# A new order for GpSimd, and one later slot for VectorE, inside a small attention with routing

### What does this kernel compute?

```python
def _attention(x, Wq, bq, Wk, bk, Wv, bv, Wo, bo):
    ...
    scores = jnp.einsum('bqhd,bkhd->bhqk', q, k) / math.sqrt(dh)
    attn = jax.nn.softmax(scores, axis=-1)
    out = jnp.einsum('bhqk,bkhd->bqhd', attn, v).reshape(b, s, d)
    return out @ Wo + bo

x = x + _layernorm(_attention(x, Wq, bq, Wk, bk, Wv, bv, Wo, bo), ln1_g, ln1_b)
probs = jax.nn.softmax(xt @ gate_w + gate_b, axis=-1)
top_v, top_i = jax.lax.top_k(probs, K)
```

### What was edited?

In a step GpSimd did: split of maxima (m+1), split of queries and keys (m+4), row transfers, power (m-2), shift of the rows by the bias, gain, sum and copy. Now it does: split of maxima, row transfers (those that stood one step earlier), shift of the rows, split of queries and keys, power, gain, sum, copy. Behind the last sequence (m >= 32) shift, power and sum stand ahead of the transfers. The loop has one step more. VectorE normalises one slot later, in (3,0).

```diff
+                def shift(b):
+                    tiles = row[:, 2 * b:2 * b + 2, 0:D]
+                    nc.gpsimd.tensor_tensor(tiles, tiles, over(b1[:], 2, 1), ALU.add).then_inc(x_shifted, 1)
+
                 def join(b):
                     tiles = row[:, 2 * b:2 * b + 2, 0:D]
-                    nc.gpsimd.tensor_tensor(tiles, tiles, over(b1[:], 2, 1), ALU.add).then_inc(x_shifted, 1)
                     pool.wait_ge(normed, b + 1)
...
-                for m in range(N + 12):
+                for m in range(N + 13):
                     j = m % 4
                     if exists(m + 1):
                         split_max(m + 1, (j + 1) % 4)
+                    c, quarter = (m - 1) // 4 - 2, (m - 1) % 4
+                    if m >= N and exists(m - 2):
+                        shift(m - 2)
+                        power(m - 2)
+                        join(m - 2)
+                    if 0 <= c < PARTS:
+                        if quarter == 0:
+                            label(c, 0)
+                            pool.wait_ge(routed, c + 1)
+                        if quarter == 2:
+                            label(c, 1)
+                        scatter(c, quarter // 2, quarter % 2)
+                    if m < N and exists(m - 2):
+                        shift(m - 2)
                     if exists(m + 4):
                         split(m + 4, j)
-                    c = m // 4 - 2
-                    if 0 <= c < PARTS:
-                        if j == 0:
-                            label(c, 0)
-                            pool.wait_ge(routed, c + 1)
-                        if j == 2:
-                            label(c, 1)
-                        scatter(c, j // 2, j % 2)
-                    if exists(m - 2):
+                    if m < N and exists(m - 2):
                         power(m - 2)
                         join(m - 2)
...
-                            if (g, k) == (2, 3) and exists(m - 2):
+                            if (g, k) == (3, 0) and exists(m - 2):
                                 normalise(m - 2)
```

### What did one profiled run look like?

One profiled execution on the slowest core, in us unless ns is written; L12 is line 12 of the kernel. 1 busy time (PEld: TensorE's weight loads), 2 busy tenths in 40 slices (PEclk: granted clock), 3 DMA queues, 4 the chain that ended last, 5 costly groups with the idle time before them and its releaser, 6 DMA issues. The chain is left out here.

```text
span 2819.4 us, 56983 instructions
## 1 busy us (share of the span) xinstructions
PE 2284.0 (81%) x17560; PEld 1664.8 (59%) x17560; DVE 1837.7 (65%) x6227; ACT 1308.3 (46%) x3833; POOL 1186.7 (42%) x1514
## 2 busy tenths in 40 slices
PE   3889325998888879880899999999999998899820
PEld 3489312554444445440677777777777776788820
DVE  6567564775555555643777777777777776555547
ACT  1133221654434343440566666666666665454423
POOL 2746521333434343445334343343433433455544
PEclk9999655987666676675999999999999999999965
DMA  6268344543333333302000000000000000677673
GB/s 130 69 195 243 114 134 46 57 51 46 41 44 42 43 43 43 42 17 88 7 5 4 4 6 4 4 4 4 4 6 4 4 2 4 199 208 207 204 202 94
DMA packets 165834, 188.16 MB, mean 67 GB/s; under 512 B 17968, under 2 KB 131760, under 8 KB 165296
## 3 DMA queue, kind: packets, MB, share of 16 engines
q1 hardware_dynamic: 152368, 159.10, 26.9%
q0 software_dynamic: 13312, 27.49, 2.8%
HBM read 116.26 MB, written 46.43 MB: 58 GB/s over the span
## 5 line engine op out<-in xcount | busy, mean ns | idle before, releaser
L1821 POOL TENSOR_TENSOR a_prob<-a_prob,a_rec 128x256 f32<-128x256 f32 (+1 forms) x512 | 413.0, 826 | 629.4 <-DVE a_rec L1922 629.4
L1842 ACT ACTIVATE a_prob<-a_prob,a_nmax 128x128 f32<-128x128 f32 (+1 forms) x1024 | 452.7, 444 | 283.1 <-DVE a_nmax L1909 283.1
L1249 ACT ACTIVATE f_prob<-f_ps_t 128x512 f32<-128x512 f32 x512 | 300.8, 600 | 428.2 <-PE f_ps_t L1543 427.3
L1337 DVE TENSOR_REDUCE f_nmax<-f_ps_s 128x2 f32<-128x512 f32 x512 | 346.1, 687 | 188.8 <-PE f_ps_s L1534 184.1
L1534 PE MATMUL f_ps_s<-f_ks,f_qs 65*128 65x256 bf16 x1024 | 251.1, 336 | 107.9 <-DVE f_nmax L1337 96.3
L1909 DVE CUSTOM_DVE_ANT_0 a_prob<-a_ps_s,a_future 128x128 f32<-128x128 f32 (+1 forms) x1024 | 304.2, 353 | 12.4 <-issue 1.9
L677 POOL DMA_INDIRECT scratch_outs<-y,places x224 | 226.3, 1010 | 85.8 <-issue 84.6
L1543 PE MATMUL f_ps_t<-f_qs,f_ks 68*128 68x256 bf16 x1024 | 240.5, 324 | 7.9 <-DMA f_qs<-f_mT 6.7
L2002 PE MATMUL a_ps_t<-ident,a_prob 128*128 128x128 f32 x1536 | 233.6, 282 | 7.2 <-ACT a_probT L1851 4.5
L1990 PE MATMUL a_ps_s<-a_kT,a_qT 64*128 64x128 f32 (+1 forms) x2048 | 237.3, 350 | 0.0
L577 PE MATMUL a_ps_q<-a_slab_hi,a_w_hi 128*128 128x256 f32 x512 | 167.3, 327 | 64.7 <-DVE a_slab_lo L1938 49.8
(11 more groups left out here) (281 smaller groups left out, 4954.9 us busy)
## 6 DMA issues: line engine op xcount, KB each, us to landing
w<-in_w SPq DMA_DIRECT2D x112, 578.0 KB, 3.9
xr<-scratch_rows SPq DMA_DIRECT2D x112, 130.0 KB, 2.2
f_qs<-f_parts SPq DMA_DIRECT2D x192, 64.0 KB
f_ks<-f_parts SPq DMA_DIRECT2D x192, 64.0 KB
scratch_xnT<-xnT_b SPq DMA_DIRECT2D x16, 256.0 KB, 2.0
scratch_x_rows<-x SPq DMA_DIRECT2D x4, 1024.0 KB, 5.5
f_slab<-scratch_xnT SPq DMA_DIRECT2D x32, 128.0 KB, 2.1
a_slab<-scratch_xnT SPq DMA_DIRECT2D x32, 128.0 KB, 2.1
```

The lines of the kernel that those rows point to most:

```text
L1249: nc.scalar.activation(prob[g % 2][:, k, :], ps_t[h % 2][:], ACT.Exp).then_inc(exp_done, 1)
L1337: nc.vector.tensor_reduce(nmax[j % 2][:, :, h], ps_s[h % 2][:].rearrange("p (r k) -> p r k", r=2), AX_X, ALU.max, negate=True).then_inc(ma ...
L1821: last = nc.gpsimd.tensor_tensor(cols, cols, over(rec[p % 2][:, q, :], (q + 1) * P, 2), ALU.mult)
L1842: last = nc.scalar.activation(prob[p % 4][:, h, cols], prob[p % 4][:, h, cols], ACT.Exp, bias=nmax[p % 2][:, q, h:h + 1], scale=-1.0, accu ...
```

### How fast was the old version?

| what | value |
|---|---|
| median of 3 runs | 2815.29 us |
| profiled execution, its own time | 2821.17 us |
| its span | 2819.4 us |
| TensorE, VectorE, ScalarE, GpSimd busy | 81%, 65%, 46%, 42% |
| mean granted TensorE clock, whole span | 0.855 |
| starts of the normalising pair of VectorE before the first row transfer | 577.25, 594.30, 611.21 us |
| starts of the transfer of the maxima (SyncE L1102), later steps | 879.60, 906.72, 934.69 us |

### What happened to the run time?

The edit saved 6.3% of the run time.

The changed kernel took 2639.7 us (median of 4 runs, 2613.12 to 2647.41) against 2814.81 us before; the ratio is 0.9368, with a 95% interval of 0.9297 to 0.9438. Its profiled execution took 2635.49 us, with a span of 2633.7 us and a mean granted clock of 0.905 (before: 0.855). Medians are of all executions of a kernel; the ratios leave out the few executions that came over 1.5% above the fastest of the same kernel.

A forecast was written before the change was run, and what follows sets the result against it. The prediction took some 22 steps to be bound by GpSimd's late power, stalling VectorE and TensorE and halving the clock. Of a 240 us floor gain it expected 165 us, at about 20.5 us a step: 2650 us, range 2585 to 2730.

The forecast's parts named there:

- What bound the kernel: From step 8, some 22 steps of about 28 us: power some 5 us late behind four row transfers; VectorE idle 4.73 us.
- the wait costs more than its idle time: Behind the stall, granted clock goes from 1.00 to 0.50 for about 14 us or longer; without it a step took 17.05 us.
- GpSimd's work fits in a 17 us step: GpSimd's maxima, transfers, shift, split and power take about 12 us against a slot at 12.8 us; the stall should be gone.
- the mean step: In the 22 steps: about 20.5 us each, 165 us less in all, above a floor of 17.05 us a step.
- The mechanism behind the caution: At full clock the maxima's transfer queues behind query and key stacks, once holding TensorE 1.57 us; row transfers now run beside them.
- The end: The step added at the end of the loop costs next to nothing.
- The way to slower: Clock stays at 0.50 with TensorE fully busy, about 29.3 us a step: 2844 us; chance of slower 0.04.

### Why was the prediction right, and where a term of it was off?

The forecast was 2650 us (2585 to 2730); 2639.7 us was measured.

The words used here: the row transfers are the indirect DMAs that GpSimd issues, four in a step; the power is GpSimd's power -0.5 of the norm's variance; VectorE's normalising pair needs it; the maxima are those of the scores, which TensorE needs from VectorE. The 22 steps are those between the normalising of sequence 5 and that of sequence 27.

**What bound the kernel.** The prediction said that the power came some 5 us late because four row transfers stood in front of it, that VectorE and behind it TensorE waited for it, and that this set the length of some 22 steps. That held, and it is the main cause. In those steps TensorE waited 78.2 us for the maxima before and 5.0 us after. With only GpSimd's order changed and VectorE's slot left alone, the kernel took 0.9297 of the time before (the whole change: 0.9368). With the transfers kept at the end of the step but behind the power, and VectorE's later slot, it took 0.9306, so moving them to the start of the step is not the cause. With the change in place and the power made late by 5 us of idle work on GpSimd, the kernel took 2760.7 us, which brings back 121 of the 175 us that the change had gained. The 22 steps of its profiled execution, one of its slower ones, took 566.3 us, against 405.0 in the changed kernel and 610.5 before.

**That the wait costs more than its idle time.** It held, and is the larger part. Over those 22 steps TensorE's idle time fell by 62.5 us and its busy time, for the same matmuls, by 143.0 us, while the mean granted clock rose from 0.69 to 0.96. With the power made 5 us late again, 20.9 us more idle time came with 140.4 us more busy time at 0.69; with the power 2.5 us late, 9.9 us came with 41.5 us at 0.86. The prediction has the clock fall behind the wait; in the trace it often fell within it. At 914.33 us the clock fell, and the idle time of TensorE that had begun at 910.46 us ended at 915.77. A page of the Trainium skill, "TensorE: Matmul & The Clock Gate" (HAM oscillation — how this bites in real kernels), tells of a loop in which a wait in every round puts the array back to half clock each time; the kernel before is such a loop, with a wait for another engine in the place of one for data. The trace agrees as far as that the clock fell 18 times in its 22 steps, so not once in every step; three of these times it stayed at 0.50 for 44 us, longer than a step.

**That GpSimd's work fits in a 17 us step.** The prediction counted about 12 us of GpSimd's work up to the power, against a slot of VectorE at 12.8 us. Its terms (0.8, 5.1, 0.7, 3.5 and 1.0) add up to 11.1, so 0.9 us of the 12 stand in no term. It held: in the 22 steps the power ended 0.9 to 1.7 us ahead of VectorE's pair. The later slot was not needed for it: with the new order and the old slot VectorE waited 0.3 us at most. Moving the slot alone left a wait of 3.5 us on average and a ratio of 0.9851.

**The term that was mis-sized: the mean step.** The prediction took a fall of the clock in every second or third step, at 6 to 7 us, and one or two stretches that stay low, for 20.5 us a step and 165 us in all. Measured were 18.41 us a step and 205.5 us. In the 22 steps the clock fell 4 times (near 752, 827, 905 and 947 us) and not 7 to 11 times, and never stayed low for a whole step. The four steps with a fall took 22.2 to 23.5 us and the other 18 took 17.4 us on average, so a fall cost some 5.3 us and not 6 to 7. The mechanism behind the caution came true in part: TensorE now waits for the transfer of the maxima 8 times, 10.6 us in all (before, in the same 22 steps, once for 1.6 us), and two of the falls follow such waits of 2.3 us. The timeline of the changed kernel around 905 us:

```profile
904.83 0.39 PE L1552 MATMUL f_ps_t<-f_qs,f_ks 68*128 68x256 bf16 x2 [2.28 <-DMA f_qs<-f_mT]
...
905.50 0.59 PE L1552 MATMUL f_ps_t<-f_qs,f_ks 68*128 68x256 bf16 x2
```

The other two falls follow another wait, of 0.78 us for the maxima from VectorE; the one near 752 us:

```profile
751.36 0.39 PE L1543 MATMUL f_ps_s<-f_ks,f_qs 65*128 65x256 bf16 x2 [0.78 <-DVE f_nmax L1346]
```

That the row transfers beside the other DMA work lengthen the transfer of the maxima was not shown. It fits that TensorE waited 3.9 us for it, and 1.1 us at most, with the row transfers kept at the end of the step.

**Why the sum came out close all the same.** The gain in the 22 steps was put 40 us too low. Against it stood 19.8 us of loss elsewhere in the profiled execution that no term stood for. 14.2 of them lie ahead of the 22 steps, where the clock was at 0.50 for 20 us in which it had been at 0.98, in code that the change does not touch. Another 10.6 us are in no step at all: the two profiled executions lie 185.7 us apart and the medians 175.1. So the closeness to the median owes something to luck. Single executions of the changed kernel differ by more than that miss: 2613 us at a mean clock of 0.915, 2647 us at 0.900.

**The end.** The prediction gave the added step next to nothing. Two effects nearly cancel. Behind the last normalising pair more transfers are left, 36 in place of 28, since they come one step later and behind the sum: from that pair to the start of the last transfer it was 45.6 us before and 58.1 us after. The steps ahead of it got shorter, 42.9 us in place of 52.8 from the pair of sequence 27 to the last pair. From the pair of sequence 27 to the end of the last transfer it is 99.4 us before and 101.9 us after, 2.5 us of loss. The last transfer in the timeline of the kernel before, then of the changed kernel:

```profile
1320.18 0.97 POOL L1209 DMA_INDIRECT scratch_rows<-row,slot  x1 [0.31 <-issue]
```

```profile
1131.37 0.97 POOL L1212 DMA_INDIRECT scratch_rows<-row,slot  x1 [0.30 <-issue]
```

**The way to slower.** The case in which the clock stays at 0.50 with TensorE busy throughout did not come about in the changed kernel; no stretch of a step's length was at 0.50. It did show with the power made 5 us late, in about every fourth step; such a step took 28.5 us there, where the prediction had estimated 29.3.

### What carries over to other kernels?

On an engine that takes its work in order, put what another engine waits for ahead of what nobody waits for; four transfers of 1.27 us each had stood before one power of 0.7 us. When a wait that recurs in every step holds TensorE, read the granted clock of a whole step before pricing it: here each microsecond of idle time removed took more than two of busy time with it. That factor is no constant: with the power 5 us late, 20.9 us of idle time came with 140.4 us of busy time. Compare the same work in both traces (from one sequence to another), and split it into idle and busy time of TensorE; that tells a wait from a clock.

### What did the runs show of the hardware that was not expected?

The clock fell after idle times of TensorE much shorter than the 5.3 us of the kernel before: after 1.09 us with the power 2.5 us late, and after 2.28 and 0.78 us in the changed kernel. It did not do so each time: in the changed kernel no fall followed idle times of 1.45 us (ended at 664.15 us), 1.35 us (735.13) and 1.55 us (793.58). With the power 2.5 us late TensorE ran at 0.86 on average over the 22 steps, so most of its time was at full clock.

The time at 0.50 was 7 to 10 us in the four falls of the changed kernel, 14 to 17 us in most steps of the kernel before, and 44 us in three places. What decides between these lengths was not tested here. Nor does the sum of the idle time tell the clock: with VectorE's later slot alone TensorE was idle 78.4 us in the 22 steps, at 0.79, and with the power 5 us late only 39.7 us, at 0.69.
